# A depthwise causal convolution on TensorE: the 64 stationary columns of each matmul issued as two matmuls of 32

### What is the reference?

```python
# x: (8, 512, 256); K = 64 taps; h = 256 channels in each of two branches
def _causal_dw_conv(v, w, b):                # v: (batch, channel, time), w: (256, 1, 64)
    c, k = v.shape[1], w.shape[-1]
    y = lax.conv_general_dilated(v, w, window_strides=(1,), padding=[(k - 1, 0)],
                                 dimension_numbers=('NCH', 'OIH', 'NCH'), feature_group_count=c)
    return y + b[None, :, None]
z = jnp.einsum('bth,eh->bet', x, w_in) + b_in[None, :, None]
za, zb = z[:, :h, :], z[:, h:, :]
ca = _causal_dw_conv(za, w_a, b_a)
cb = _causal_dw_conv(zb, w_b, b_b)
cat = jnp.concatenate([ca * sigmoid(cb), cb * sigmoid(ca)], axis=1)
y = jnp.einsum('bet,he->bth', cat, w_out) + b_out[None, None, :]
# then the residual, layer norms, top-64 routing per expert, 16 experts, the weighted sum
```

### Which lines change?

Each matmul with 64 stationary columns becomes two of 32, which write partitions 0 to 31 and 32 to 63 of the same half of the bank. The moving operand of both is the same 128 x 64 tile. Nothing else is edited.

```diff
                 for c in range(PAIRS // 2):
                     cc = g * (PAIRS // 2) + c
                     for a in range(2):
-                        op = pe.matmul(ps[a * BLK:(a + 1) * BLK, 2 * s + g, c * W:(c + 1) * W],
-                                       hankel[s][:, :, a * PAIRS + cc],
-                                       zw[:, a, 0:W, q * PAIRS + cc], start=True, stop=True)
+                        for h in range(2):
+                            at = slice(h * BLK // 2, (h + 1) * BLK // 2)
+                            op = pe.matmul(ps[a * BLK + at.start:a * BLK + at.stop, 2 * s + g, c * W:(c + 1) * W],
+                                           hankel[s][:, at, a * PAIRS + cc],
+                                           zw[:, a, 0:W, q * PAIRS + cc], start=True, stop=True)
                 op.then_inc(conv_ready, 1)
```

### What did one profiled run look like?

One profiled execution on the slowest core, in us unless ns is written; L12 is line 12 of the kernel. 1 busy time (PEld: TensorE's weight loads), 2 busy tenths in 40 slices (PEclk: granted clock), 3 DMA queues, 4 the chain that ended last, 5 costly groups with the idle time before them and its releaser, 6 DMA issues.

```text
span 588.0 us, 10712 instructions
## 1 busy us (share of the span) xinstructions
PE 520.6 (89%) x3670; PEld 461.3 (78%) x3670; DVE 365.2 (62%) x825; ACT 295.6 (50%) x504; POOL 256.0 (44%) x239
## 2 busy tenths in 40 slices
PE   7999899999999996769999999999999999999200
PEld 5788899988788874647888989888999888899200
DVE  5987435349899995954854456655455655453394
ACT  3555545444455542524655554655555665544064
POOL 1334000002222221546076666676666676633676
PEclk9999999999999998798999999999999999999755
DMA  9471698523434336116365566765566675413875
GB/s 241 135 166 33 151 254 234 157 73 101 125 116 135 123 117 222 65 46 196 118 157 118 115 163 165 178 161 117 110 164 162 177 169 116 102 23 37 174 246 205
DMA packets 64643, 83.33 MB, mean 142 GB/s; under 512 B 9824, under 2 KB 51680, under 8 KB 63584
## 3 DMA queue, kind: packets, MB, share of 16 engines
q1 hardware_dynamic: 51648, 65.30, 36.7%
q0 software_dynamic: 12288, 16.79, 16.2%
q10 hardware_dynamic: 672, 0.79, 0.5%
HBM read 60.44 MB, written 21.36 MB: 139 GB/s over the span
## 4 chain that ended last, share of the span: by engine, by line
PE 67%; issue 12%; DVE 10%; POOL 5%; DMA 3%; ACT 1%; SPq 1%; POOLq 0%; ACTq 0%; DVEq 0%
PE ps L610 51%; PE ps L720 9%; POOL rstd L477 3%; PE ps L856 2%; DVE bn L1160 1%; PE ps L755 1%; DVE fin_bn L1525 1%; DMA ffn_sum<-yrow,rowT 1%; DMA x_region<-in_L_attn_x 1%; DVE idx L1341 1%; DVE fin_scal L1535 1%; DMA x_region<-zeros 1%; PE ps L620 1%; DVE zw L1339 1%; PE ps L774 1%
## 5 line engine op out<-in xcount | busy, mean ns | idle before, releaser
L1489 DVE TENSOR_TENSOR hid<-ps,silu 128x512 f32<-128x512 f32 x64 | 44.3, 692 | 114.6 <-PE ps L610 101.8
L477 POOL TENSOR_TENSOR rstd<-vare,mhalf 128x2 f32<-128x2 f32 (+1 forms) x40 | 30.4, 760 | 191.8 <-DVE vare L1173 191.8
L610 PE MATMUL ps<-rT_hi,w_hi 128*128 128x512 f32 x256 | 100.7, 394 | 1.4 <-DVE rT_lo L1479 1.4
L610 PE MATMUL ps<-rT_lo,w_hi 128*128 128x512 f32 x256 | 100.3, 392 | 0.0
L610 PE MATMUL ps<-rT_hi,w_lo 128*128 128x512 f32 x256 | 100.1, 391 | 0.0
L556 POOL DMA_INDIRECT ffn_sum<-yrow,sidx x48 | 78.0, 1625 | 46.9 <-ACT yrow L1104 39.5
L610 PE MATMUL ps<-w_hi,hid_hi 128*128 128x256 f32 x256 | 73.6, 287 | 0.0
L610 PE MATMUL ps<-w_lo,hid_hi 128*128 128x256 f32 x256 | 72.4, 283 | 0.0
L610 PE MATMUL ps<-w_hi,hid_lo 128*128 128x256 f32 x256 | 72.4, 283 | 0.0
L1090 ACT ACTIVATE silu<-ps 128x512 f32<-128x512 f32 x64 | 38.3, 599 | 54.4 <-PE ps L610 54.4
L548 POOL DMA_INDIRECT stage<-ffn_tokens,gidx x48 | 53.8, 1120 | 21.1 <-issue 11.0
(11 more groups left out here) (160 smaller groups left out, 975.4 us busy)
## 6 DMA issues: line engine op xcount, KB each, us to landing
stage<-in_L_ffn_w SPq DMA_DIRECT2D x48, 512.0 KB, 5.1
x_region<-hankel_rows SPq DMA_DIRECT2D x16, 512.0 KB, 5.1
x_region<-in_L_attn_x SPq DMA_DIRECT2D x8, 512.0 KB, 4.3
x_region<-hankel_rows SPq DMA_DIRECT2D x32, 128.0 KB, 5.6
zw<-in_L_attn_x SPq DMA_DIRECT2D x16, 256.0 KB, 2.6
ffn_sum<-zeros SPq DMA_DIRECT2D x16, 256.0 KB, 2.5
ffn_tokens<-zw SPq DMA_DIRECT2D x16, 256.0 KB, 2.2
stage<-ffn_sum SPq DMA_DIRECT2D x8, 512.0 KB, 5.7
```

The source lines that it names most:

```text
L477: pool.tensor_tensor(rstd[k][s][:, 0:n], vare[k][s][:, 0:n], mhalf[:, 0:n], ALU.pow).then_inc(rstd_done, 1)
L610: op = pe.matmul(o, a, m, start=n == 0, stop=n == len(todo) - 1)
L1489: dve.tensor_tensor(hid[f % 2][:, :], ps[:, 3 + 2 * (f % 2), :], silu[f % 2][:, :], ALU.mult).then_inc(hid_ready, 1)
```

### How fast was the old version?

| | before |
|---|---|
| median of 3 runs | 592.49 us (592.15 to 593.11) |
| profiled execution: its own time, its span | 589.82 us, 588.0 us |
| TensorE matmul busy, share of the span | 520.6 us, 89% |
| TensorE weight load busy | 461.3 us, 78% |
| VectorE busy | 365.2 us, 62% |
| ScalarE busy | 295.6 us, 50% |
| GpSimd busy | 256.0 us, 44% |
| convolution: first start to last start of its matmuls | 64.0 to 122.5 us |

### What was expected?

The prediction took TensorE, with its matmuls and weight loads, to bound the convolution. From 592.5 us it added 57.5 us for 1024 more records and took off 0.9 us of hidden matrix wait: 649 us, range 589 to 653 us.

### Did it help?

Change in run time: +2.0%.

| | before | after |
|---|---|---|
| median of 4 runs | 592.8 us (592.15 to 594.6) | 605.05 us (602.36 to 606.75) |
| ratio | | 1.0197, 95% interval 1.0154 to 1.0241 |
| profiled execution: time, span | 589.82, 588.0 us | 604.9, 603.1 us |
| convolution: first matmul to the next stage's first transpose | 63.98 to 122.72 us | 63.76 to 133.78 us |

The changed kernel is 12 us slower; 57 us were forecast. First the page of the changed kernel: the busy totals, the slices (15 us each; the convolution is slices 5 to 9), the instruction queue (packets, MB, share), and the groups that answer to the earlier trace rows.

A forecast was written before the change was run, and what follows sets the result against it.

The forecast's parts named there:

- a convolution record costs what its moving columns cost: Convolution matmuls on TensorE: 56 ns between starts, set by 64 moving columns (54 ns at the output projection's rate), no overlap.
- The term of 1024 x 56 ns = 57.5 us more: Convolution stage: 1024 additional records at 56 ns each add 57.5 us, all on the path.
- The 0.9 us that the slower stage was to win back from the wait for the matrices: Convolution ahead of 72.24 us: about 0.9 us of the added time hides the wait for the matrices.
- One of the readings: Convolution stretch: TensorE busy throughout while VectorE and ScalarE are at half or less.
- The doubt that was priced at 592 us: Convolution: 56 ns is the weight load's; 32-column loads halve, quarters overlap, 2048 records at 28 ns, near 592 us; chance 0.14.
- The way to 587 us: Convolution: four quarters overlap wholly, transfers set 3.1 us a chunk against 3.6, saving 6 us over 12 chunks; chance 0.11.
- Everything behind the stage shifts with it: Stages after the convolution wait for it, so all of its added 57.5 us is on the path.

### Why the prediction failed

The forecast was 649 us, 57 us slower; measured are 605 us, 12 us slower (592.8 before). The direction came out as forecast, but not for the reason given: the matmuls became cheaper, and something that the prediction did not have in it made the kernel slower. That the direction fits is luck.

**The main cause of the measured time.** TensorE's program arrives in pieces of 16 KB, 256 instructions or about 128 pairs of a weight load and a matmul. The kernel before worked off 128 records in 128 x 56 ns = 7.2 us and never waited for a piece. The changed kernel does so in 2.2 us, needs twice as many pieces, and waits for eleven of the sixteen. Without the reloads of the matrices, most pieces come 3.47 us apart; beside the reloads 4.5 us on average. So a stage whose matmuls need 2048 x 17 ns = 35 us takes 70 us, where it took 59 us before. Both parts are needed for the loss: without the reloads the same gaps left the changed kernel at 589.2 us, 4 us faster than the kernel before beside it (593.3 us), which had its reloads.

That the cause of the gaps is the arrival of instructions, and not the array, the clock or the matrices, is shown in four ways: without the reloads the gaps stay, after every 127 records and at full clock; the same matmuls in a loop that is brought in once lose the gaps and are 10.7 us faster than written out (578.7 against 589.4 us); with the same reloads and half of the matmuls and instructions, whose array time is nearly the same, the kernel takes 586.7 us; and in the changed kernel itself each of the eleven gaps ends 1.3 to 1.5 us after a packet of instructions has landed. The Trainium skill has the size of a piece in "Advanced Engine Details and Errata", section ISA Cache: a cache line of 16 KB is 256 instructions. The trace agrees, with 29 packets in 0.48 MB and bursts of 127 records.

**The step that failed: "a convolution record costs what its moving columns cost", 56 ns, with no overlap between the halves of the array.** That 64 moving columns at the output projection's rate also give 54 ns was a coincidence. With one half alone a record of 64 stationary columns took 111 ns and the stage was no shorter, so the 56 ns were the mean of two halves that ran at once; the single starts in the trace of before come in pairs, with distances of about 10 and 100 ns in turn (at 80 us; mostly about 25 and 85 soon after). With one quarter alone a record of 32 stationary columns took 57 ns. So with the same 64 moving columns the time of a record within its column group went with the stationary columns, about 1.8 ns each, and the groups overlap: two quarters start a record every 30 ns, four every 17 ns. These are two points: at 32 columns the 54 ns of the moving columns would fit as well, and over the full array transposes with 128 columns started every 109 ns, which is less than 1.8 ns each. The term of 1024 x 56 ns = 57.5 us more should have been 22.5 us less array time: 57.5 us for the 1024 records before, 35 us for the 2048 now. The 0.9 us that the slower stage was to win back from the wait for the matrices was not won either: the faster matmuls waited 2.2 us for them. One of the readings was slightly off, without effect: in one of the two stretches of the kernel before that it was read from (84 to 88 us) ScalarE was busy for 54%, not half or less.

**The doubt that was priced at 592 us** (weight loads halve, quarters overlap, 28 ns a record) came nearer to the mechanism. It was too cautious by the overlap that the halves already had, 17 ns instead of 28, and it left out the supply of instructions, as the whole prediction did. The trace of before shows one instruction packet for every 128 records or so, mostly 5 to 7 us apart in this stage; to ask how soon the next can come was possible, but none of TensorE's waits in this stage was for one.

**The way to 587 us**, by which the quarters overlap and the transfers then set the pace, had the overlap right and the pace wrong. With one quarter's matmuls alone, which leave array and instructions with time to spare, the stage ends at 113 us and the kernel takes 582.3 us: that is about where the reloads alone would put it. The changed kernel does not get there, as the instructions set its pace.

**Everything behind the stage shifts with it**, as forecast: of 15.1 us between the profiled spans, 11.1 arise in the stage. The other 4 go with more time at 1.2 GHz behind it (2.4 us around the end of the router, 1.4 us in the first expert). No run isolates them, and executions of the kernel before differ by as much (589.8 to 594.6 us).

The Trainium skill, in "TensorE: Matmul & The Clock Gate", section Part 3: Packing small matmuls — row/col tiling, has matmuls in different column groups run at once; 111 ns for one half alone and 56 ns for two agree. The same page's section LDWEIGHTS (loading the stationary operand) puts a weight load at its columns / 1.2 ns, 53 ns for 64 and 27 ns for 32. Records in one column group took 111 and 57 ns, about twice that, so here the measurement decides. Whether the weight load takes that time was not tried.

### What carries over to other kernels?

Before costing a change to many small matmuls, read whether the matmuls of different column groups already overlap: the mean distance between starts is not what one costs, and leaving out one group's matmuls tells. Then count instructions: written-out code on TensorE that works off 256 of them in less than the time to the next piece (3.5 us here, 4.5 us on average beside heavy transfers) waits for its own program. A loop whose body is brought in once does not, and idle stretches named "issue" that end at steps of 256 instructions, not at the work's own steps, are the sign of it.

### What did the runs show of the hardware?

- A float32 record of 64 moving columns takes 111 ns with 64 stationary columns and 57 ns with 32, within one column group. Whether the weight load itself or something else that goes with the stationary columns takes this time was not tried.
- Four column groups start a weight load and a matmul every 17 ns, on average.
- Pieces of 256 instructions came 3.3 to 3.5 us apart at best, with next to no other traffic (4 to 5 GB/s in all); beside reloads, at up to 274 GB/s, it was 4.5 us on average.
- In the changed kernel a packet of 16 KB took 0.9 to 1.7 us, and TensorE, where it was waiting, went on 1.3 to 1.5 us after it had landed.
- A loop body of two chunks, some 530 instructions, was brought in once and ran five more turns without another wait of that kind, at 0.2 us a turn.
- After an idle stretch of 4.7 us the granted clock stood at 0.50, and 254 records took 6.63 us instead of 4.7.
